# Hand-placed function tables in the attention of a decoder layer's last stage, with a new order of its steps

### Which function is being tuned?

```python
nx = _rmsnorm(X, g1)                      # X: a layer-normed copy of x
Q = (nx @ Wq.T) ...                       # 4 heads of 64
Kc = nx @ Wkc.T;  Vc = nx @ Wvc.T         # one key and one value head
attn = softmax(Q @ Kc.T / 8)
X = X + (attn @ Vc) @ Wo.T
nx = _rmsnorm(X, g2)
rw = softmax(nx @ Wr.T + expert_bias)     # router, top 2 of 8
shared = (silu(nx @ sW1.T) * (nx @ sW3.T)) @ sW2.T
specialist = sum over the two experts chosen of weight * swiglu_e(nx)
x = x + X + shared + specialist
```

### Which lines change?

Two table sets are loaded by hand. `natural_log_exp_and_others` is loaded ahead of the logarithm where it isn't there already, and `exp_and_others` ahead of the tanh where it isn't there already; the exponentials run under either. The first step of the routed experts loads `exp_and_others` too. In each case the call stands behind the waits of its step. All numbers of `MOE_PLACE` are replaced; the length of a turn (46.0) stays. The diff, with the places of TensorE and of ScalarE that are spoken of below:

```diff
 MOE_PLACE = {
-    ("PE", "XT"): (6.634, -5.138),
-    ("PE", "QK"): (9.439, -4.427, 3.26),
...
-    ("PE", "S"): (52.714, 56.632, 65.218, 71.316, 74.738, 82.82, 85.095, 87.216),
...
-    ("PE", "RT"): (133.557,),
-    ("PE", "H1"): (121.623, 143.216),
-    ("PE", "H3"): (145.636, 152.494),
...
-    ("PE", "RK"): (164.694,),
...
-    ("ACT", "NORM"): (76.613, 92.012),
-    ("ACT", "YS"): (101.668, 112.761),
...
-    ("ACT", "H1"): (127.972, 153.473),
...
+    ("PE", "XT"): (13.634, 13.634),
+    ("PE", "QK"): (15.773, 15.773, 16.971),
...
+    ("PE", "S"): (60.289, 63.12, 70.287, 73.556, 77.949, 80.184, 86.185, 95.527),
...
+    ("PE", "RT"): (151.665,),
+    ("PE", "H1"): (142.119, 152.888),
+    ("PE", "H3"): (113.254, 154.83),
...
+    ("PE", "RK"): (167.594,),
...
+    ("ACT", "NORM"): (85.103, 85.103),
+    ("ACT", "YS"): (89.482, 101.198),
...
+    ("ACT", "H1"): (141.103, 146.029),
...
 }
...
     def scalar_program(eng):
+        loaded = "natural_log_exp_and_others"
+
+        def need(table_set):
+
+            nonlocal loaded
+            if loaded != table_set:
+                eng.preload_act_table_set(table_set)
+                loaded = table_set
+
...
                 eng.wait_ge(s_pu, 8 * b + TT * (qh + 1))
                 after(eng, s_y, 2 * b + qh - 1)
+                need("natural_log_exp_and_others")
                 eng.activation(RS[:, q], pu[:, q], ACT.Ln).then_inc(s_ln, 1)
                 eng.wait_ge(s_ln, 2 * b + qh + 1)
                 eng.activation(RS[:, q], RS[:, q], ACT.Exp, scale=-1.0).then_inc(s_rc, 1)
...
                 eng.wait_ge(s_h1, 2 * b + c + 1)
                 after(eng, s_hlo, 2 * b)
+                need("exp_and_others")
                 eng.activation(TH[:, c, :], pb[1 - c][:, :], ACT.Tanh, scale=0.5 / WS).then_inc(s_th, 1)
...
+        eng.preload_act_table_set("exp_and_others")
         rows_out(0)
         for p in range(NP + 2):
```

More of the change, by code:

```diff
@@ L1963 @@
 MOE_PLACE = {
[21 rows of a table removed]
-    ("ACT", "NORM"): (76.613, 92.012),
-    ("ACT", "YS"): (101.668, 112.761),
-    ("ACT", "F1"): (119.122,),
-    ("ACT", "F3"): (120.053,),
-    ("ACT", "H1"): (127.972, 153.473),
[L1990 to L2019, removed]
[21 rows of a table added]
+    ("ACT", "NORM"): (85.103, 85.103),
+    ("ACT", "YS"): (89.482, 101.198),
+    ("ACT", "F1"): (115.542,),
+    ("ACT", "F3"): (117.255,),
+    ("ACT", "H1"): (141.103, 146.029),
+    ("ACT", "H3"): (147.669, 160.577),
+    ("ACT", "R1"): (161.433,),
@@ new lines @@
+    ("ACT", "R3"): (163.486,),
+    ("ACT", "SPLIT"): (31.369, 31.369),
+    ("DVE", "N1"): (-91.862,),
+    ("DVE", "N4"): (-2.691,),
+    ("DVE", "XT"): (1.08, 11.086),
+    ("DVE", "QK"): (18.551, 18.551, 18.551),
+    ("DVE", "MX"): (18.21, 23.15, 24.178, 25.084, 33.455, 33.455, 33.455, 36.665),
+    ("DVE", "NORM"): (85.594, 97.678),
+    ("DVE", "WO"): (113.64, 113.64),
+    ("DVE", "F3"): (119.353,),
+    ("DVE", "FT"): (129.825, 129.825),
+    ("DVE", "RT"): (144.846,),
+    ("DVE", "H1"): (117.912, 153.597),
@@ new lines @@
+    ("DVE", "H3"): (129.078, 156.87),
+    ("DVE", "O"): (162.42, 167.228),
+    ("DVE", "R1"): (162.221,),
+    ("DVE", "R2"): (154.483,),
+    ("DVE", "R3"): (173.91,),
+    ("DVE", "RK"): (140.884,),
+    ("DVE", "SPLIT"): (57.11, 64.195),
+    ("POOL", "NP1"): (-72.858,),
+    ("POOL", "NP2"): (4.794,),
+    ("POOL", "YS"): (109.808, 122.027),
+    ("POOL", "NP3"): (138.024,),
+    ("POOL", "XR"): (94.55,),
+    ("POOL", "H3"): (170.008, 182.026),
+    ("POOL", "SC"): (200.037, 200.037, 211.994, 215.231),
@@ L2020 @@
+    ("SP", "MR"): (47.486,),
 }
```

### What does the profiler show before the change?

How to read it: one execution, slowest core, us unless ns; L and a number is a source line. 1 busy time by engine, 2 the same in 40 slices (tenths; PEclk the granted TensorE clock), 3 DMA queues, 4 the chain that set the end, 5 groups by cost and what they waited for, 6 DMA issues and landing times. The chain is left out here.

```text
span 1867.9 us, 48947 instructions
## 1 busy us (share of the span) xinstructions
PE 1730.8 (93%) x18067; PEld 1016.6 (54%) x18067; DVE 1349.8 (72%) x3433; ACT 1171.6 (63%) x2285; POOL 1023.0 (55%) x1070
## 2 busy tenths in 40 slices
PE   6999999999999999988999999998899999899994
PEld 3666677666666666663333333322445555456663
DVE  5877676666767576647688888895677886776777
ACT  2666566655566565535788888884566676545552
POOL 3677666666666666555444433304236664557665
PEclk9999999999999999997999999997999999999997
DMA  6433222222333223241332333200101110224365
GB/s 197 114 76 70 65 63 62 66 62 65 81 70 69 58 71 69 59 75 47 69 69 58 69 66 62 58 17 29 35 24 47 58 53 30 83 84 142 116 223 202
DMA packets 102729, 141.51 MB, mean 76 GB/s; under 512 B 16448, under 2 KB 66656, under 8 KB 102496
## 3 DMA queue, kind: packets, MB, share of 16 engines
q1 hardware_dynamic: 95584, 119.44, 26.8%
q0 software_dynamic: 6912, 18.95, 2.8%
HBM read 53.77 MB, written 33.90 MB: 47 GB/s over the span
## 5 line engine op out<-in xcount | busy, mean ns | idle before, releaser
L836 POOL TENSOR_TENSOR a_P_lo<-a_PR,a_P_hi 128x384 f16<-128x384 f32 (+1 forms) x384 | 378.9, 1001 | 269.2 <-ACT a_PR L645 123.3
L1486 DVE TENSOR_REDUCE x_NM<-x_pm 128x1 f32<-128x512 f32 x512 | 321.5, 683 | 70.0 <-PE x_pm L1223 67.4
L754 DVE CUSTOM_DVE_ANT_0 a_pm<-a_pm,a_causal 128x128 f32<-128x128 f32 (+3 forms) x512 | 243.2, 511 | 133.0 <-PE a_pm L525 128.8
L1406 ACT ACTIVATE x_PR<-x_pS 128x512 f32<-128x512 f32 x512 | 283.8, 595 | 65.6 <-PE x_pS L1239 60.7
L645 ACT ACTIVATE a_PR<-a_pS 128x384 f32<-128x384 f32 (+1 forms) x384 | 202.3, 527 | 149.6 <-PE a_pS L549 144.9
L648 ACT ACTIVATE a_P_hi<-a_pS 128x384 f16<-128x384 f32 (+1 forms) x384 | 203.4, 530 | 26.7 <-PE a_pa L568 26.6
L1251 PE MATMUL x_pa<-x_PR,x_V 128*32 128x256 f32 x2048 | 162.3, 401 | 0.0
L525 PE MATMUL a_pm<-a_KA,a_QA 128*128 128x128 f16 (+3 forms) x512 | 125.0, 304 | 39.8 <-issue 19.1
L547 PE MATMUL a_pS<-a_QA,a_KA 128*128 128x512 f16 (+3 forms) x512 | 153.1, 303 | 2.1 <-ACT a_P_hi L648 1.5
L548 PE MATMUL a_pS<-a_QB,a_KB 128*128 128x512 f16 (+3 forms) x512 | 148.6, 303 | 0.0
L566 PE MATMUL a_pa<-a_V_hi,a_P_hi 128*128 128x65 f16 x1280 | 135.8, 194 | 0.9 <-POOL a_P_lo L836 0.8
(11 more groups left out here) (417 smaller groups left out, 4950.3 us busy)
## 6 DMA issues: line engine op xcount, KB each, us to landing
a_QA<-a_nat_q_hi SPq DMA_DIRECT2D x128, 128.0 KB, 2.3
first_keys<-sent SPq DMA_DIRECT2D x80, 129.0 KB, 2.5
a_KA<-a_nat_k_hi SPq DMA_DIRECT2D x64, 128.0 KB, 2.3
a_KA<-a_nat_k_lo SPq DMA_DIRECT2D x64, 128.0 KB, 2.4
a_QB<-a_nat_q_lo SPq DMA_DIRECT2D x64, 128.0 KB, 2.3
a_KB<-a_nat_k_hi SPq DMA_DIRECT2D x64, 128.0 KB, 2.3
e_ga<-back SPq DMA_DIRECT2D x16, 512.0 KB, 6.2
first_keys<-in_w SPq DMA_DIRECT2D x12, 512.0 KB, 3.9
```

The costliest lines, as they stand in the source:

```text
L754: eng.tensor_tensor_reduce(out=pm[i % 2][:, 0:n], in0=pm[i % 2][:, 0:n], in1=causal[:, T - n:T], scale=1.0, scalar=NEG, op0=ALU.add, op1=A ...
L836: eng.tensor_tensor(P16[1][:, m % RH, 0:n], PR[:, m % RF, 0:n], P16[0][:, m % RH, 0:n], ALU.subtract).then_inc(s_el, 1)
L1406: eng.activation(PR[:, kc, j, :], pS[i % 2][:, :], ACT.Exp, scale=SCALE).then_inc(s_e, 1)
L1486: eng.tensor_reduce(NM[:, v % 2, c:c + 1], ring_bank("max", v, n)[:, :], AX.X, ALU.max, negate=True).then_inc(s_red, 1)
```

### What were the times without the change?

| | before |
|---|---|
| median of 3 runs | 1867.46 us |
| the profiled execution | 1869.62 us |
| its span | 1867.9 us |
| TensorE (PE) busy | 1730.8 us, 93% |
| VectorE (DVE) busy | 1349.8 us, 72% |
| ScalarE (ACT) busy | 1171.6 us, 63% |
| GpSimd (POOL) busy | 1023.0 us, 55% |
| table loads at lines 2426 and 2428 (logarithm, its exp) | 13 and 13, 16.7 us each line |
| table loads at line 2449 (tanh) | 1, 1.3 us |

### Faster or slower?

New time over old: 1.0047, so close to no change.

The kernel became slower: 1880.11 us (median of 5 runs, 1876.47 to 1880.34) against 1870.44 us for the kernel before in the same comparison. The ratio is 1.0047, 95% interval 1.003 to 1.0065, which is 5.6 to 12.2 us.

What follows compares the result with a forecast made beforehand. TensorE was taken to bound the changed stage. Gains of 3 us (a filled wait) and 2.5 us (fill and drain) less 2 us (loads behind waits) gave about 3.5 us, so 1864 us; 1854 to 1873 us in 8 cases of 10.

Steps and rivals of the forecast that it cites:

- TensorE bounds the stage, and sparing ScalarE 20 us buys almost nothing: Changed stage: TensorE busy 40.28 of 41 us a turn; two table loads fewer a turn spare ScalarE about 20 us, almost none on the path.
- The wait for the low half of Q is filled, 3 us: Settled turns: H3's second half between second and third projection fills TensorE's 3.7 us wait over five turns, gaining some 3 us.
- The other wait that the prediction counted to the settled turns: TensorE's wait for the row maxima, 4.0 us, named among the largest parts of its idle time in settled turns.
- The new order recovers 2 or 3 us while the pipeline fills and drains: Fill and drain: TensorE idles 6.7 us in one window and 4.5 us; a better order may recover 2 or 3 us.
- A load behind its wait costs 2 us: Between H1's first half and its tanh: 1.28 us added, perhaps 0.3 us a turn lost before H3, 2 us in all.
- The rival: H3 and steps packed behind it find inputs late; turns lose 1 us net, ending near 1875 us; slower by over 0.2%: 0.27.

Runs made afterwards that it cites:

- the two repairs: Changed kernel with row maxima and second sequence's statistics back in old places for the start, loads ahead of waits, none at the routed experts' head: 1865.68 us, ratio 0.9995.

### Why was the prediction wrong?

The prediction gave 1864 us, a gain of 3.5 us, from three terms: 3 us for a wait that the new order fills, 2.5 us from a better filling and draining pipeline, less 2 us for table loads that stand behind their waits. It counted from 1867.46 us; in the comparison the kernel before took 1870.44 us, which is 3.0 us of the miss. The kernel became 5.6 to 12.2 us slower; from the first transposition of the changed stage to the end the traces show 582.0 us before and 588.4 us after.

- **TensorE bounds the stage, and sparing ScalarE 20 us buys almost nothing.** Right in the main. ScalarE was 18.0 us less busy; the loads spared were 13 (16.7 us), not 16. With both faults of the change repaired and two loads a turn instead of four, a settled turn still took 40.50 us, against 40.27 us before.
- **The wait for the low half of Q is filled, 3 us.** The wait did go, from 3.7 to 0.2 us. But other waits took its place: between the outputs of the third and the fourth sequence TensorE idled 0.71 us before, all of it for the low half of Q, and 0.70 us after, 0.35 for the low half of Y and 0.32 for H3's input. So this step failed too: it took what one wait would lose as gained by the turn. The turn even grew, from 40.27 to 40.64 us, in steps that count as busy: from start to start the matmuls for the sums of the exponentials took 3.87 us of it, 3.50 before. Why they take longer in the new order isn't shown. The other wait that the prediction counted to the settled turns, 4.0 us for the row maxima, lies wholly ahead of 1381 us, in the fill.
- **The new order recovers 2 or 3 us while the pipeline fills and drains.** This is the step that failed most, and with it the sign. The new order starts the first sequence 5.3 us later, and that is the main cause of the loss. With two places undone for the start alone (the row maxima sent after the fifth weight load instead of the seventh, the second sequence's statistics behind the first sequence's copies) the same kernel took 583.0 us instead of 588.4 us. With the place of the maxima alone undone it took 585.1 us, so the maxima's way through the DMA queue cost some 3.3 us and the statistics the other 2.2 us. The prediction read the idle time of the fill from a window, 6.7 us, and took it for something that a new order would shorten. But 4.0 us of it lie ahead of 1285.9 us, in the cross-attention; the changed stage had 2.7 us of it. And it did not follow the first sequence through the new places, from which both delays could have been read. The drain, from the fifth sequence's output to the last, took 83.2 us, 83.4 us before.
- **A load behind its wait costs 2 us.** Right in kind and too small. The wait for H3's input was forecast at 0.3 us a turn and measured 0.32 us. With the loads moved ahead of the waits, and the one at the head of the routed experts left out, 3.4 us came back: 0.7 us before the first sequence's output, 2.0 us between the first and the last, 0.7 us behind it. The load at the head of the experts was not in the sum at all.
- **What the two repairs give together.** With both, the time from the stage's start to the end was 579.7 us, where 588.4 less 5.5 and 3.4 us gives 579.5 us. The agreement is partly luck: up to the last sequence's output the two gave 1.6 us less than singly, behind it 1.5 us more, mostly where the granted clock was low for a longer or a shorter time. That the two costs are separate is therefore likely and not shown part by part. Nor is a gain of the mended change over the kernel before: 2.3 us by one trace each, and by whole times a ratio of 0.9995 (0.998 to 1.0009).
- **The range and the rival.** The rival named packed steps that find their inputs late, 1 us a turn. They were late, by 0.67 us a turn (H3's input and the low half of Y), but that only replaced the wait that had gone. The turn's growth of 0.37 us is the smaller part of the loss. Neither half of the change alone was better: the new places alone took 592.2 us (TensorE then waits 1.3 us a turn for an exponential behind the compiler's loads), the loads by hand alone 589.2 us (27 loads, each behind its wait).

The load at the head of the routed experts, kernel after (timelines of ACT, then of PE):

```profile
1654.44 1.28 ACT L2943 ACT_TABLE_LOAD   x1 [3.86 <-PEq L2782]
1655.73 1.02 ACT L2925 ACTIVATE e_xt<-e_pX 128x1024 f16<-128x1024 f16 x1
```
```profile
1656.91 0.39 PE L2873 MATMUL e_pH<-m_w_hi,e_xt 128*128 x1 [1.83 <-ACT e_xt L2925]
```

It follows 3.86 us of idle time, in which the table already lay there since the last tanh. TensorE waits 1.83 us for the rows, 1.22 us before: 0.6 us directly. From the first transposition of rows to the first output of the experts it is 15.9 us, 13.6 us before, since the matmuls that follow run for some 3 us at the lower clock. The four kernels with this load had 15.4 to 15.9 us there; the four without it had 13.4, 13.6, 13.6 and once 15.0 us, with the lower clock too. How much of the clock's share belongs to the load stays open.

### What carries over to other kernels?

A cyclic order that suits the settled turn can be bad for the first one: what costs nothing ahead of a busy engine stands straight in the path when a single sequence is under way, so follow the first sequence through a new order engine by engine, the DMA queue too. Put a table load ahead of its step's wait, where the engine idles anyway, and don't load a table that is already there. And when the work ahead of a change varies by more than the change does, measure the traces from where the change begins; but a difference of one or two microseconds between single traces can still be the clock.

### What did the runs show of the hardware?

TensorE's granted clock was low while it waited at the start of the stage: 0.50, the lower of its two levels (1.2 GHz), in a stretch of 10 us in which it waited for VectorE's row maxima and then for their DMA (stretch, length, PE, PEld, DVE, ACT, POOL busy, clock, DMA):

```profile
1310.00:1320.00 10.00, 5.49 (x23) 2.16 (x23) 9.51 (x23) 2.23 (x6) 1.18 (x2) 0.50 0.40 130
```

In the kernel before it was 0.50 there too, between 1300 and 1312 us. But in the kernel after the first four projections behind the first scores took 0.61 to 0.63 us each, against 0.38 or 0.39 us before, and all twelve of Q 3.7 us, against 2.8 us. Whether the late wait is the reason stays open: with both repairs, where the first scores came after 25.7 us and no DMA was waited for, the same twelve took 4.0 us. The two grown waits at the start sum to 3.8 us more than before ((2.44 - 0.79) + 2.19), and the first scores came 5.3 us later. Smaller waits have about half of the rest: up to the first scores TensorE idled 10.7 us, 6.0 us before.

A table load took 1.283 us in every kernel, under either set. The Trainium skill, ScalarE: Activation LUTs, section What ACT_TABLE_LOAD costs, gives 1283 ns for the load and adds about 1380 ns for a drain, 2.66 us for each switch. The load agrees. The drain isn't seen: the row ahead of the load ends at 1415.39 us, the load runs from 1415.41 to 1416.69 us, and the logarithm starts at 1416.71 us. Where page and trace differ, the trace decides: here a switch costs 1.3 us.
